# Graph attention and message layer on 8 cores: four more pairs of units cross by transposing DMA, with POOL parting and joining their words

**Trace summary.** One profiled execution on the slowest core, in us unless ns is written; L12 is line 12 of the kernel. 1 busy time (PEld: TensorE's weight loads), 2 busy tenths in 40 slices (PEclk: granted clock), 3 DMA queues, 4 the chain that ended last, 5 costly groups with the idle time before them and its releaser, 6 DMA issues. The chain is left out here.

```text
span 198.8 us, 4105 instructions; the slowest of 8 cores (197.8 to 198.8 us)
## 1 busy us (share of the span) xinstructions
PE 186.5 (94%) x1480; PEld 139.3 (70%) x1480; DVE 140.4 (71%) x287; ACT 143.1 (72%) x266; POOL 81.2 (41%) x129
## 2 busy tenths in 40 slices
PE   8869999999999999999999999999999999999970
PEld 8646887866676775757677676667767775899970
DVE  0144976798998899598986759999576831352673
ACT  2343789898998999979998597999859791012452
POOL 1264583669300190065453404564432499330000
PEclk9999999999999999999999999999999999999996
DMA  5999799899899805376474277456465409940022
GB/s 99 191 203 259 173 209 203 197 256 255 130 283 222 248 6 100 110 111 140 101 167 125 53 83 166 126 108 164 76 132 147 117 7 273 310 156 2 3 106 106
DMA packets 31683, 29.43 MB, mean 148 GB/s; under 512 B 21840, under 2 KB 23824, under 8 KB 31536
## 3 DMA queue, kind: packets, MB, share of 16 engines
q1 hardware_dynamic: 26832, 18.10, 38.8%
q0 software_dynamic: 3968, 10.16, 22.7%
q10 hardware_dynamic: 864, 0.92, 1.8%
HBM read 12.52 MB, written 1.05 MB: 68 GB/s over the span
## 5 line engine op out<-in xcount | busy, mean ns | idle before, releaser
L765 DVE CUSTOM_DVE_ANT_0 ring<-scores,mask 128x1024 f32<-128x1024 f32 x64 | 76.9, 1211 | 2.9 <-PE scores L1028 2.7
L636 ACT ACTIVATE ring<-ring,low 128x1024 f32<-128x1024 f32 x64 | 73.4, 1147 | 6.4 <-DVE low L765 6.1
L1015 PE MATMUL bank<-ident,ring 128*128 128x128 f32 x440 | 67.6, 278 | 2.2 <-ACT probsT L621 1.5
L1015 PEld LDWEIGHTS bank<-ident,ring 128*128 128x128 f32 x440 | 50.8, 140 | 23.4 <-issue 12.4
L1028 PE MATMUL scores<-k_stack,q_stack 128*128 128x512 f32 x128 | 55.7, 466 | 0.4 <-DVE low L765 0.4
L621 ACT ACTIVATE probsT<-bank 128x512 f32<-128x512 f32 x64 | 37.7, 590 | 7.3 <-PE bank L1015 6.0
L1003 PE MATMUL pv<-probsT,v_rows 128*32 128x256 f32 x440 | 34.0, 385 | 0.1
L789 DVE COPY probsT<-bank 128x512 f32<-128x512 f32 x38 | 26.1, 687 | 7.2 <-PE bank L1015 6.9
L500 POOL COPY probsT<-k_parts 128x1024 uint16<-128x1024 uint16 x18 | 20.3, 1153 | 10.7 <-DMA k_parts<-xT_sb 10.7
L1028 PEld LDWEIGHTS scores<-k_stack,q_stack 128*128 128x128 f32 x128 | 22.7, 190 | 1.7 <-DVE low L765 1.3
L465 POOL TENSOR_TENSOR guard<-sums,recip 128x8 f32<-128x8 f32 x8 | 1.7, 209 | 50.9 <-DVE recip L798 50.9
(11 more groups left out here) (101 smaller groups left out, 233.2 us busy)
## 6 DMA issues: line engine op xcount, KB each, us to landing
k_parts<-xT_sb SPq DMA_DIRECT2D x36, 128.0 KB, 2.9
q_stack<-adjT_dram POOLq DMA_DIRECT2D x4, 512.0 KB, 6.2
k_stack<-adjT_dram POOLq DMA_DIRECT2D x4, 512.0 KB, 10.3
mask<-adj_dram POOLq DMA_DIRECT2D x6, 256.0 KB, 8.2
k_stack<-k_parts SPq DMA_DIRECT2D x8, 128.0 KB, 4.6
k_stack<-k_parts POOLq DMA_DIRECT2D x8, 128.0 KB, 4.3
rows<-x_dram SPq DMA_DIRECT2D x1, 1024.0 KB, 12.4
xT_sb<-xT_dram SPq DMA_DIRECT2D x3, 256.0 KB, 6.1
```

The source lines that it names most:

```text
L636: act.activation(ring[:, e % RING, :], ring[:, e % RING, :], ACT.Exp, bias=low[:, e:e + 1], scale=-1.0, accum_out=sums[:, e // OCT % 2, e ...
L765: nc.vector.tensor_tensor_reduce(ring[:, e % RING, :], scores[:, e % 2, :], mask[:, query_tile(e), :], -SCALE, 3e38, ALU.add, ALU.min, low ...
L1015: mm = nc.tensor.transpose(banks[bank][:, c * P:(c + 1) * P], ring[:, t % RING, k * P:(k + 1) * P], ident[:, :])
```

**Starting point.**

| what | before |
|---|---|
| time, median of 3 runs (lowest to highest) | 201.89 us (201.51 to 202.10) |
| the profiled execution's own time | 200.62 us |
| its span, slowest of 8 cores | 198.8 us |
| spans of the 8 cores | 197.8 to 198.8 us |
| mean granted TensorE clock of the cores | 0.990 to 0.998 |
| PE busy | 186.5 us (94%) |
| DVE busy | 140.4 us (71%) |
| ACT busy | 143.1 us (72%) |
| POOL busy | 81.2 us (41%) |

**Task.**

```python
# x: (8, 1024, 256) float32; adj: (1024, 1024) int32, about 1.6% ones; 8 heads of 32
def _L0_gnn_ref(h, adj, Wq, bq, Wk, bk, Wv, bv, Wo, bo):
    q = split_heads(h @ Wq.T + bq)
    k = split_heads(h @ Wk.T + bk)
    v = split_heads(h @ Wv.T + bv)
    scores = jnp.einsum('bhqd,bhkd->bhqk', q, k) * scale
    scores = jnp.where((adj == 0)[None, None, :, :], -jnp.inf, scores)
    attn = jax.nn.softmax(scores, axis=-1)
    out = jnp.einsum('bhqk,bhkd->bhqd', attn, v)
    out = out.transpose(0, 2, 1, 3).reshape(b, n, D_MODEL)
    return out @ Wo.T + bo

def _L1_gnn_ref(x, adj, W, b):
    Wi, Wj = (W[:, :Din], W[:, Din:])
    mi = jnp.einsum('bkd,od->bko', x, Wi)
    mj = jnp.einsum('bkd,od->bko', x, Wj)
    a = adj.astype(x.dtype)
    deg = a.sum(axis=1)
    return deg[None, :, None] * (mi + b) + jnp.einsum('ij,bjo->bio', a, mj)

x = _layernorm(x + _L0_gnn_ref(x, adj, ...), axis=-1)
x = _layernorm(x + _L1_gnn_ref(x, adj, ...), axis=-1)
```

**Patch.** For pairs 26, 34, 42 and 50 (`PARTED`, the second pair of octets 3 to 6) the second half of each unit crosses by DMA too. POOL first parts the 32-bit values into low and high 16-bit words in a buffer of its own, one transposing DMA crosses both, and POOL joins the words into `probsT`; the ring buffer is free when POOL has parted it. The first bank of units 28, 36, 44 and 52 is evicted by VectorE in place of ScalarE. The sync queue gathers the words of a crossed pair directly behind its two crossings, no longer behind the first crossing of the next pair. The program is built with a smaller scratch for descriptors of POOL's DMAs (4096).

```diff
+PARTED, PLACE = (26, 34, 42, 50), 2
+DVE_FIRST = (28, 36, 44, 52)
 def is_crossed(t):
-    return t - t % 2 in CROSSED
+    return t - t % 2 in CROSSED + PARTED
+        parted_words, parted_turned = (sb(n, [P, 2, 2, KEYS, P], U16) for n in ("parted_words", "parted_turned"))
# sync
-            for t in CROSSED:
-                cross(t)
-                if t - 2 in CROSSED:
-                    gather_words(t - 2)
-                cross(t + 1)
-                if t + 2 not in CROSSED:
+            def cross_parted(t):
+                sp.wait_ge(parted, partings(t))
+                if partings(t) > 2:
+                    sp.wait_ge(parted_joined, partings(t) - 2)
+                sp.dma_start_transpose(parted_turned[:, t % 2, :, :, :].rearrange("p w k n -> p (w k) n"), parted_words[:, t % 2, :, :, :].rearrange("p w k n -> p (w k n)")).then_inc(parted_crossed[t % 2], 16)
+            for t in sorted(CROSSED + PARTED):
+                if t in PARTED:
+                    cross_parted(t)
+                    cross_parted(t + 1)
+                else:
+                    cross(t)
+                    cross(t + 1)
                     gather_words(t)
# POOL
+            def part(pair):
+                for t in (pair, pair + 1) if pair in PARTED else ():
+                    pool.wait_ge(probs_made, t + 1)
+                    if partings(t) > 2:
+                        pool.wait_ge(parted_crossed[t % 2], (partings(t) - 1) // 2 * 16)
+                    pool.tensor_copy(parted_words[:, t % 2, :, :, :], ring[:, t % RING, HALF:N].bitcast(U16).rearrange("p (k n w) -> p w k n", k=KEYS, w=2)).then_inc(parted, 1)
+            def join_parted(pair):
+                for t in (pair, pair + 1) if pair in PARTED else ():
+                    pool.wait_ge(parted_crossed[t % 2], (partings(t) + 1) // 2 * 16)
+                    pool.wait_ge(pv_made, t - OCT + 1)
+                    pool.tensor_copy(turned_place(t, 1).bitcast(U16).rearrange("p k (n w) -> p k n w", w=2),
+                                     parted_turned[:, t % 2, :, :, :].rearrange("p w k n -> p k n w")).then_inc(parted_joined, 1)
             for p in range(PAIRS - 1):
                 odd, even = 2 * p + 3, 2 * p + 4
+                part(OCT * odd + PLACE)
                 guard_cols(2 * p + 2)
                 scale_bias(p)
                 join(odd, 0)
                 ...
+                join_parted(OCT * odd + PLACE)
                 find_edges(odd)
                 deviation(p)
                 join(odd, 1)
-                join(odd, 2)
+                if even < OCTETS:
+                    part(OCT * even + PLACE)
                 ...
                 guard_cols(odd)
                 bias_x1(p)
                 if even < OCTETS:
                     join(even, 0)
+                    join_parted(OCT * even + PLACE)
                     find_edges(even)
                     join(even, 1)
-                    join(even, 2)
# ScalarE
-                    nc.scalar.activation(turned_place(t, 0), banks[bank][:, :]...)
+                    if t not in DVE_FIRST:
+                        nc.scalar.activation(turned_place(t, 0), banks[bank][:, :]...)
# VectorE, before it fills the ring buffer of unit e
-                    if e >= RING and is_crossed(e - RING):
+                    if e >= RING and is_parted(e - RING):
+                        dve.wait_ge(parted, partings(e - RING))
+                    elif e >= RING and is_crossed(e - RING):
                         dve.wait_ge(crossed[e % RING], crossings(e - RING) * 16)
# VectorE, evictions
-                if 0 <= t < UNITS and t not in ACT_BOTH and not is_crossed(t):
-                    bank, count = place("turn", 2 * t + 1)
+                if t in DVE_FIRST or 0 <= t < UNITS and t not in ACT_BOTH and not is_crossed(t):
+                    half = 0 if t in DVE_FIRST else 1
+                    bank, count = place("turn", 2 * t + half)
                     ...
# TensorE, the product with the values
+                    for t in PARTED:
+                        if t // OCT == o:
+                            pe.wait_ge(parted_joined, partings(t + 1))
-                        v = v_late[:, k - KEYS, :, :] if k >= KEYS and is_crossed(OCT * o + 2 * h) else v_rows[:, k, :, :]
+                        v = v_late[:, k - KEYS, :, :] if k >= KEYS and OCT * o + 2 * h in CROSSED else v_rows[:, k, :, :]
-    nc = bacc.Bacc("TRN2", target_bir_lowering=False, num_devices=1)
+    nc = bacc.Bacc("TRN2", target_bir_lowering=False, num_devices=1, dynamic_dma_scratch_size=4096)
```

More of the change, by code:

```diff
@@ L77, with is_parted @@
 MLP_STEPS, HIGH_STEPS, LOW_STEPS, OWN_STEPS = ((39, 39), (41, 42)), (40, 42), (40, 42), (41, 42)
+DVE_FIRST = (28, 36, 44, 52)
 def is_crossed(t):
-    return t - t % 2 in CROSSED
+    return t - t % 2 in CROSSED + PARTED
+def is_parted(t):
+    return t - t % 2 in PARTED
 def halves_on_pe(t):
@@ L285, in gnn_layers @@
         crossed, gathered = [sem(f"crossed{r}") for r in range(RING)], [sem(f"gathered{s}") for s in range(SLOTS)]
+        parted, parted_crossed, parted_joined = sem("parted"), [sem(f"parted_crossed{i}") for i in range(2)], sem("parted_joined")
         joined, v_moved = sem("joined"), sem("v_moved")
@@ L300, in crossings, with partings @@
         def crossings(t):
-            return sum(is_crossed(n) and n % RING == t % RING for n in range(t + 1))
+            return sum(is_crossed(n) and not is_parted(n) and n % RING == t % RING for n in range(t + 1))
+        def partings(t):
+            return 2 * PARTED.index(t - t % 2) + t % 2 + 1
         def free_of(use):
@@ L620, in _ @@
                         act.wait_ge(pv_made, t - OCT + 1)
-                    nc.scalar.activation(turned_place(t, 0), banks[bank][:, :].rearrange("p (k n) -> p k n", n=P), ACT.Copy).then_inc(turned_kept[bank], 1)
+                    if t not in DVE_FIRST:
+                        nc.scalar.activation(turned_place(t, 0), banks[bank][:, :].rearrange("p (k n) -> p k n", n=P), ACT.Copy).then_inc(turned_kept[bank], 1)
                     if t in ACT_BOTH:
@@ L784, in _ @@
                 t = u - LAG
-                if 0 <= t < UNITS and t not in ACT_BOTH and not is_crossed(t):
-                    bank, count = place("turn", 2 * t + 1)
+                if t in DVE_FIRST or 0 <= t < UNITS and t not in ACT_BOTH and not is_crossed(t):
+                    half = 0 if t in DVE_FIRST else 1
+                    bank, count = place("turn", 2 * t + half)
                     dve.wait_ge(turned_made[bank], count + 1)
-                    nc.vector.tensor_copy(turned_place(t, 1), banks[bank][:, :].rearrange("p (k n) -> p k n", n=P)).then_inc(turned_kept[bank], 1)
+                    nc.vector.tensor_copy(turned_place(t, half), banks[bank][:, :].rearrange("p (k n) -> p k n", n=P)).then_inc(turned_kept[bank], 1)
                 if u - 2 in DEGREE_STEPS[2:]:
@@ L995, in multiply @@
                         pe.wait_ge(v_kept, len(V_STEPS))
-                if first == NT // 2 and crossed_pairs(o):
+                if first == NT // 2:
                     if o == CROSSED[0] // OCT:
                         pe.wait_ge(v_moved, 4 * 16)
-                    pe.wait_ge(joined, 2 * pair_of(crossed_pairs(o)[-1]) + 2)
+                    if crossed_pairs(o):
+                        pe.wait_ge(joined, 2 * pair_of(crossed_pairs(o)[-1]) + 2)
+                    for t in PARTED:
+                        if t // OCT == o:
+                            pe.wait_ge(parted_joined, partings(t + 1))
                 for k in range(first, first + PV_BATCH):
                     for h in range(HG):
-                        v = v_late[:, k - KEYS, :, :] if k >= KEYS and is_crossed(OCT * o + 2 * h) else v_rows[:, k, :, :]
+                        v = v_late[:, k - KEYS, :, :] if k >= KEYS and OCT * o + 2 * h in CROSSED else v_rows[:, k, :, :]
                         mm = nc.tensor.matmul(pv[h * DH:(h + 1) * DH, 0:2 * P], v[:, o % 2, h * DH:(h + 1) * DH],
```

**Estimate beforehand.** In octets 3 to 6 TensorE was taken to set the pace, ScalarE close behind. About 0.5 us less per octet gives about 2.0 us over four; 201.9 less 2.0 is 199.9 us, range 197.8 to 202.8 us.

**Outcome.** Slower: a run takes 1.8% more time than it did.

| | before | after |
|---|---|---|
| time, median (lowest to highest) | 202.00 us (201.51 to 202.49), 4 runs | 205.43 us (204.93 to 207.07), 4 runs |
| ratio, 95% interval | | 1.0184 (1.0122 to 1.0246) |
| profiled execution's time; span of its slowest core | 200.62; 198.8 us | 205.30; 203.5 us |
| PE, DVE, ACT, POOL busy | 186.5, 140.4, 143.1, 81.2 us | 184.9, 140.1, 141.8, 98.8 us |

The kernel became slower by 1.8%, about 3.4 us. 199.9 us was forecast, in a range of 197.8 to 202.8. In the experiments some executions took 2 to 12% longer, mostly with the cores of one die at a granted TensorE clock of about 0.85, and the medians and ratios there are of the other executions alone. A ratio is an estimate with its own 95% interval, and not the quotient of the two medians.

The account below looks back on a forecast made before the run.

Parts of the forecast that it names:

- TensorE could give 4.6 us, and ScalarE's room makes it 2.0: Octets 3 to 6: eight second-bank turns leave TensorE, 4.6 us; ScalarE's little idle time limits the gain to about 2.0 us.
- ScalarE's relief of 0.6 us: Octets 3 to 6: ScalarE loses four evictions of 590 ns, 2.4 us, or 0.6 us an octet.
- Eight more transposing transfers run: New pairs of octets 3 to 6: eight more transposing transfers, but no word copies for these pairs; no time given.
- a line of 3.14 us on the sync queue: Ring buffers of crossed units: a transfer was said to take 3.14 us to land.
- VectorE may not refill a ring buffer before its crossing lands: Crossed units: refills wait for landing; about 0.6 us lost at each of eight places, half won back, about 204 us.
- the sync queue stopping at the gathering of a pair and for POOL's parting: Sync queue: it now stops for one pair's gathering and POOL's parting before issuing the next crossing; part of the 204 us case.
- The chance given to a slower time, 0.19: Whole kernel: chance 0.19 of being slower by over 0.3%.
- POOL has room, but its parting can delay its guards and its deviation: Octets 3 to 6: sixteen more POOL copies, 18 us, fit its idle time; parting can delay its guards and deviation.
- VectorE takes four first banks, and still comes out with less work: Octets 3 to 6: VectorE loses eight evictions of 687 ns and takes four first banks, ending with less work.
- Startup and the tail stay as they are: Before and behind the units: startup and tail were forecast unchanged.

**Why the prediction was wrong.**

**The main cause.** The change put eight transposing DMAs of the four new pairs on the sync queue, two at a time, just ahead of the transposing DMA (the crossing) of the next pair's first unit (28, 36, 44, 52). Each holds that in-order queue for at least 1.23 us. The crossings of these four units left 3.0, 2.1, 4.4 and 3.5 us after their data were there (medians over the cores), against 0.1, 0.6, 0.5 and 0.1 us before, and VectorE, which may not refill a ring buffer until its crossing has landed, waited for crossings 5.6 to 7.8 us on every core, where before it had not waited for any. Units 28 to 56 took 63.98 us against 60.26 (whole kernel 1.0184 times before). With eight transfers of that size added to the kernel before, their data used by nobody, they took 64.38 us (whole kernel 1.0244); with the same eight issued behind the crossings they took 61.08 (1.0018). In the changed kernel, moving its transfers behind those crossings, and POOL's joins of them behind its edge tests, brought 63.98 down to 60.61 (1.0062); leaving the transfers out brought it to 59.02, so they cost 5.0 us there.

**TensorE could give 4.6 us, and ScalarE's room makes it 2.0.** The direction held, the term was too big. With the new transfers left out and all else in place, the kernel gained 0.5% (ratio 0.9953, 0.9913 to 0.9993), 1.2 us in units 28 to 56. The estimate let an octet shorten by 0.5 us, from ScalarE's relief of 0.6 us and its idle time, read as 0.3 to 1.5 us of each 16 where 16 us less its busy times, 15.66 and 14.80, give 0.34 and 1.20. Without the new transfers TensorE was busy 3.5 us less in the stretch, but it idled 3.1 us for ScalarE and VectorE, against 1.4 before; at the longest of these places it stood 1.18 us before a bank that ScalarE had yet to empty.

**"Eight more transposing transfers run", with no term in the sum.** This is the step that failed. Their cost was counted nowhere. What went wrong was not their data but their issue, which was in the way of the next crossings. A misread row goes with it: a line of 3.14 us on the sync queue, which joins two transfers, was read as the time that one takes to land. Its kind of row gives the time on the queue, from the first issue to the end of the second. The landing, from another view, is 3.1 us as well, so the number looked right, but it stands for something else: each transfer holds the queue for 1.2 us or more. A count of the queue ahead of unit 28 would have shown it: in the kernel before its gatherings are out at 83.6 us and the next data are ready at 84.0, so there is 0.5 us of room for at least 2.5 us of new issues.

**VectorE may not refill a ring buffer before its crossing lands: named as the strongest way to a slower time, about 204 us.** The right wait, with another reason and too low a price. It was to come from the sync queue stopping at the gathering of a pair and for POOL's parting. The first was so before the change as well, and the second did not happen: on all eight cores the parted words were ready 0.8 to 4.0 us before their transfer left, and it left within 0.1 us of the end of what stood ahead of it on the queue. The queue was busy issuing. The price was 0.6 us at each of eight places, 4.8 us, half of it won back. Measured were four or five waits on a core, of up to 2.4 us each, 5.6 to 7.8 us in all, and units 28 to 56 took 5.0 us more than with the new transfers left out. The chance given to a slower time, 0.19, rested on no count of the queue.

**POOL has room, but its parting can delay its guards and its deviation.** POOL had the room: its sixteen copies took 17.4 us, against 18 forecast, and with them in place and only the transfers gone the kernel was faster than before. They seem to cost elsewhere. A pair of VectorE's normalisations that ran in 0.72 us in the kernel before took 2.29 us while POOL's copies ran, and TensorE waited 1.35 us for it (in the run with the transfers behind the crossings). The same overlap is in the kernel before, where no wait of TensorE for it is seen. The Trainium skill, SBUF — State Buffer, SBUF: two separate sides, says of the port pair that VectorE and GpSimd share that it is "an **exclusive lock**, not a bandwidth split", for VectorE's instructions in a two-port mode, or with two SBUF inputs against an instruction of GpSimd that reads SBUF. The slowed pair agrees with such a lock; that these instructions run in that mode no trace here shows, and no run took the overlap away.

**VectorE takes four first banks, and still comes out with less work.** Putting them back to ScalarE left units 28 to 56 at 64.30 us, 63.98 in the change (whole kernel 1.0111, 1.0070 to 1.0151, against 1.0184, 1.0122 to 1.0246): not the cause.

**Startup and the tail stay as they are.** Nearly: the start is the same within its spread (24.56 against 24.40 us), units 56 to 63 gained 0.8 us and the time behind unit 63 grew by 0.5. These two were not pursued.

Why the variant with its transfers behind the crossings still ends 0.6% above the kernel before and not below it is only partly settled: 0.35 us of it lies in units 28 to 56, with one late crossing on each core (0.8 to 1.9 us of waiting) and 1.0 us a core in which TensorE waits for normalisations, and 0.5 us behind unit 63.

**What to carry to other kernels.**

An engine's DMA queue is a resource with a program order, like a compute engine: for a transfer that "nobody waits for", count how long its issue holds the queue (here 1.22 us for a transpose of 128 x 1024 16-bit words) and what stands right behind it. Put transfers with slack behind those with none, even where that makes them later, and look again at the crossings further back. In a timeline, ask of a DMA row whether it is time on the queue or time to landing before it enters a sum.

**What the runs showed of the hardware.**

- The place of a transposing transfer on its queue mattered far more here than the number of them. With eight more in the change the others landed after 3.2 us (median of the slowest core; 3.1 before); eight idle ones in the kernel before cost 4.1 us ahead of the urgent ones and 0.8 us behind them. The Trainium skill, DMA: Bandwidth & Descriptors, Rules for kernel authors, says of spreading DMAs over issuing engines that it "only saves sequencer issue time"; here that time on the queue is most of the cost. No run here issued them from another engine.
- Two normalisations of 128 x 256 on VectorE, 0.72 us together on their own, took 2.29 us while POOL copied 16-bit words from SBUF to SBUF. Over the kernels measured here, on all cores, 312 single ones without an overlap took 0.40 to 0.42 us, and 135 of the 139 that began during such a copy took 0.72 to 1.32 us. The masking into the ring, 1.21 us, and the evictions from PSUM, 0.69 us, did not slow in such an overlap.
